# The second copy of 64 token columns: from VectorE to GpSimd for two of three tiles

### What is the reference?

```python
h = tok(x, Wp, bp)                       # (16, 36, 192)
h = layernorm(h + attention(h))          # the norm that the change touches
h = layernorm(h + experts(h))
# layernorm: (x - mean) / sqrt(var + 1e-5) over the 192 features
```

### What does the change do?

For the first two tiles of each group VectorE writes only the 192 columns. GpSimd waits for each of these tiles and copies columns 128 to 191 of `tok_t` to columns 192 to 255, from SBUF to SBUF; this stands in its list behind the split of the experts' weights and ahead of the residual rows of the group. The transposes of these two tiles wait for GpSimd's copies, through a new semaphore. The third tile is as before.

```diff
@@ GpSimd
             lo_part(ffn_lo[:], ffn_hi[:], ffn_f[:], ffn_lo_s, 0)
             for g in range(GROUPS):
+                for t in range(TILES - 1):
+                    rows = tile_rows(t)
+                    pool.wait_ge(tok_s, norms.index(("", g, t)) + 1)
+                    nc.gpsimd.tensor_copy(tok_t[0:rows, t, DIM:256], tok_t[0:rows, t, 128:DIM]).then_inc(twin_s, 1)
                 residual_rows(g, h1_lo_s, B_FFN)
@@ VectorE, normalise_tokens
                 ins = nc.vector.tensor_scalar(tok_t[0:rows, t, 0:DIM], src, mean, rstd, ALU.subtract, ALU.mult)
-                if layer == "":
+                if layer == "" and t == TILES - 1:
                     ins = nc.vector.tensor_scalar(tok_t[0:rows, t, DIM:256], src[:, 128:DIM], mean, rstd, ALU.subtract,
                                                   ALU.mult)
                 ins.then_inc(tok_s, 1)
@@ TensorE, to_features
-                    pe.wait_ge(tok_s, norms.index(("", g, t)) + 1)
+                    if t < TILES - 1:
+                        pe.wait_ge(twin_s, (TILES - 1) * g + t + 1)
+                    else:
+                        pe.wait_ge(tok_s, norms.index(("", g, t)) + 1)
```

More of the change, by code:

```diff
@@ L241, in vit_tower @@
         ld_bias = sem("ld_bias")
-        st_out, zeros_s = sem("st_out"), sem("zeros_s")
+        st_out, zeros_s, twin_s = sem("st_out"), sem("zeros_s"), sem("twin_s")
         zeroed, band_s = sem("zeroed"), sem("band_s")
```

### What does the profiler show before the change?

How to read it: one execution, slowest core, us unless ns; L and a number is a source line. 1 busy time by engine, 2 the same in 40 slices (tenths; PEclk the granted TensorE clock), 3 DMA queues, 4 the chain that set the end, 5 groups by cost and what they waited for, 6 DMA issues and landing times.

```text
span 112.8 us, 3470 instructions
## 1 busy us (share of the span) xinstructions
PE 101.0 (90%) x1349; PEld 90.4 (80%) x1349; DVE 78.4 (69%) x239; ACT 71.1 (63%) x198; POOL 29.8 (26%) x42
## 2 busy tenths in 40 slices
PE   6999799999999999999999999999959868797940
PEld 4698699799898899799988998999958767684910
DVE  0555827983992976508695897987868779988670
ACT  4656949387559974895865659672366456558360
POOL 4002543969941700000393540000004500000000
PEclk9999999999999999999999999999999999999999
DMA  3999999500000000000000000000000000000202
GB/s 75 332 307 349 397 400 381 176 5 0 6 0 9 3 0 6 0 0 6 0 0 0 6 6 0 0 6 0 0 3 6 3 0 0 6 0 0 72 12 79
DMA packets 5179, 7.47 MB, mean 66 GB/s; under 512 B 1324, under 2 KB 3756, under 8 KB 5164
## 3 DMA queue, kind: packets, MB, share of 16 engines
q1 hardware_dynamic: 4796, 6.98, 18.1%
q10 hardware_dynamic: 368, 0.28, 0.8%
HBM read 6.81 MB, written 0.44 MB: 64 GB/s over the span
## 4 chain that ended last, share of the span: by engine, by line
PE 60%; DVE 16%; ACT 7%; DMA 5%; issue 5%; SPq 4%; DVEq 0%; ACTq 0%
PE proj L920 11%; PE outp L1050 7%; PE score L1005 7%; DMA x_f<-x_t 5%; PE proj L905 4%; PE trans L1029 3%; PE outp L884 3%; PE proj L906 3%; PE proj L909 3%; PE proj L912 3%; PE proj L913 3%; SPq L370 2%; PE proj L1067 2%; ACT ln_ln L562 2%; DVE ln_st L733 2%
## 5 line engine op out<-in xcount | busy, mean ns | idle before, releaser
L548 ACT ACTIVATE pt_t<-trans,image_t 108x216 f32<-108x216 f32 (+1 forms) x42 | 14.5, 420 | 1.4 <-PE trans L1029 1.3
L424 POOL TENSOR_TENSOR h_res<-h_hi,bias 128x288 f32<-128x288 f32 x8 | 5.2, 667 | 23.3 <-DVE h_lo L757 23.2
L532 ACT ACTIVATE score<-d_t 128x296 f32<-128x296 f32 (+2 forms) x16 | 6.5, 409 | 6.2 <-DVE d_t L697 6.1
L1005 PE MATMUL score<-k_t,q_t 64*36 64x37 f32 (+1 forms) x416 | 10.3, 196 | 0.0
L1005 PEld LDWEIGHTS score<-k_t,q_t 64*36 64x36 f32 x416 | 9.0, 111 | 1.2 <-issue 0.7
L707 DVE TENSOR_REDUCE sm_t<-score 128x8 f32<-128x288 f32 (+1 forms) x16 | 6.9, 434 | 2.8 <-ACT score L532 2.8
L726 DVE TENSOR_TENSOR x_lo<-outp,x_hi 128x288 fp32r<-128x288 f32 x12 | 5.4, 451 | 4.9 <-ACT x_hi L555 4.8
L694 DVE TENSOR_REDUCE mx_t<-score 128x8 f32<-128x296 f32 (+2 forms) x16 | 7.1, 443 | 2.4 <-PE score L1013 1.3
L920 PE MATMUL proj<-wv_hi,h_hi 128*108 128x384 f32 (+1 forms) x24 | 8.2, 344 | 0.2 <-DVE wv_hi L659 0.2
L508 ACT ACTIVATE q_t<-proj 128x288 f32<-128x288 f32 x12 | 4.9, 412 | 5.2 <-PE proj L913 5.0
L562 ACT ACTIVATE ln_ln<-ln_mv,const 108x1 f32<-108x1 f32 (+1 forms) x12 | 3.5, 293 | 7.4 <-DVE ln_mv L736 7.4
(11 more groups left out here) (192 smaller groups left out, 337.0 us busy)
## 6 DMA issues: line engine op xcount, KB each, us to landing
wqk_f<-w_qk SPq DMA_DIRECT2D x2, 512.0 KB, 8.0
ffn_f<-f_w SPq DMA_DIRECT2D x1, 1024.0 KB, 12.4
x_f<-x_t SPq DMA_DIRECT2D x2, 432.0 KB, 6.0
wv_f<-w_v SPq DMA_DIRECT2D x1, 768.0 KB, 7.2
x_f<-x_t SPq DMA_DIRECT2D x4, 144.0 KB, 3.1
wo_f<-w_out SPq DMA_DIRECT2D x1, 576.0 KB, 9.4
wqk_f<-w_qk SPq DMA_DIRECT2D x2, 256.0 KB, 5.1
x_f<-x_t SPq DMA_DIRECT2D x1, 288.0 KB, 4.7
```

The lines of the kernel that those rows point to most:

```text
L548: nc.scalar.activation(pt_t[:, n % 2, 0:tiles, :, i], trans[0:ROWS, 0:tiles, :, 0:TOK], ACT.Copy, scale=image_t[:, i:i + 1]).then_inc(spli ...
L1005: ins = nc.tensor.matmul(s[64 * h:64 * h + TOK, im, 0:width], q, k_t[rows, n % QK_RING, im, 0:width], start=(kind == "attn" and im == 0), ...
```

### What were the times without the change?

| what | measured |
|---|---|
| median time of the runs | 115.2 us |
| profiled execution: its time; its span | 115.0 us; 112.8 us |
| TensorE busy | 101.0 us (90%) |
| VectorE busy | 78.4 us (69%) |
| ScalarE busy | 71.1 us (63%) |
| GpSimd busy | 29.8 us (26%) |
| copy of 64 columns on VectorE (line 750), median of 6 | 0.33 us |
| subtraction of 256 columns on GpSimd (line 409), mean | 0.75 us |
| third tile's projection ends, first group; second group | 58.97 us; 81.64 us |
| second tile's deviation ends (line 566), second group | 81.23 us |

### Did it help?

Change in run time: -0.61%.

The kernel after takes 114.21 us, the kernel before 114.7 us beside it (medians of 20 runs each). The ratio is 0.9939, 95% interval 0.9918 to 0.9961: 0.70 us less, between 0.45 and 0.94. The medians are over all runs, while the ratio leaves out those executions of either kernel that fell into a slower state (5 of the 20 of the kernel after). The profiled execution has a span of 111.9 us, before 112.8.

What follows compares the result with a forecast made beforehand. The prediction took TensorE (busy 90%) to bound the kernel over the whole span. Its sum was 115.2 - 0.3 = 114.9 us, with nothing from the first group; it predicted 114.8 us, range 114.0 to 115.6.

Steps and rivals of the forecast that it cites:

- the first group's term: First image group: no gain from VectorE's removed copies and no loss from GpSimd's, so nothing in the sum.
- so nothing is won: First group, third tile's statistics: they start at 59.01 us when the projection ends (58.97), not waiting for VectorE; no gain.
- The second group: Transposes after TensorE's 1.19 us idle: third tile's norm about 0.39 us sooner, transposes and all behind them 0.3 us.
- ScalarE's release of a bank: Second group, line 517: frees a bank the transposes need at 84.08 us, moves up only some 0.3 us.
- The estimate of 0.3 to 0.4 us a copy: First group, GpSimd: 64-column copies after its subtraction ends at 60.19, both done near 60.95, before TensorE's transposes at 61.34.
- The way to a slower kernel: First group: GpSimd copies of 0.75 us end at 61.69, transposes 0.4 us late; without second-group gain, 115.6 us.

### Why was the prediction right, and where it was not?

**The size.** The forecast was 114.8 us against 115.2, about 0.3 to 0.4 us less and no verdict beyond 2%; measured were 114.21 against 114.7, a ratio of 0.9939 (0.70 us less, between 0.45 and 0.94). The direction and the range held. Of the 0.6 us by which the kernel came out under 114.8, 0.5 lie in the base: 115.2 was the median of three runs, and 20 runs gave 114.7. So most of the distance comes from the base and not from the change, and that the time still fell inside the range (114.0 to 115.6) is in part luck. The forecast drop was too small, because the first group's term was put at zero; by the traces it is 0.23 us. The added-up time was 114.9, and the last 0.1 us down to 114.8 had no term of its own.

**The main cause.** VectorE no longer touches the first two tiles' banks a second time, and that acts in two ways, 0.50 us together in the traces. In the first group it hands the second tile's PSUM bank back about 0.24 us sooner (2.12 us behind VectorE's last operation ahead of the norms instead of 2.36), and the next projection of q and k, which writes to this bank, starts 0.25 us sooner: its first matmul began 0.41 us behind the start of the one before it, and now 0.16. The stretch from VectorE's last operation ahead of the norms to the transposes is 0.23 us shorter (4.83 to 4.60). In the second group VectorE comes to the third tile sooner, and the stretch from the first statistics to the transposes is 0.27 us shorter (4.55 to 4.28). With the change in the first group alone only the first stretch shortened (by 0.24 us), with the change in the second group alone only the second (by 0.29).

**The step that failed: "so nothing is won" in the first group.** The forecast looked for a gain through the third tile's statistics alone. They do wait for TensorE, not for VectorE: after the change VectorE stands idle for 0.39 us ahead of them. What was overlooked is that the same removed operation also read the bank. Three banks go round, and the projection of q and k takes those of the first and second tile as soon as the norm signals. Before, the second tile's spare copy ended at 58.53 + 0.34 = 58.87 us and that projection began at 59.13; after, the norm ended at 58.21 and it began at 58.46: 0.26 and 0.25 us behind. The first tile's removed copy gives nothing in this group: the second tile's norm starts 1.63 and 1.64 us into the stretch, and VectorE now waits 0.23 us for its deviation. Two experiments part this from the shorter list. With GpSimd's copies made and VectorE's signal ahead of a spare 0.33 us operation, so that its list was as long as before, the projection began 0.17 us behind the start of the matmul before it; with the signal behind a spare operation on the bank, 0.42 us.

**The second group: right, in size too.** The forecast was 0.3 us, from 0.39 us for VectorE, cut down because ScalarE's release of a bank also has to come sooner. TensorE's idle time ahead of the transposes fell from 1.19 to 0.91 us. With the spare 0.33 us operation behind the signal it was 1.19 again: here the length of VectorE's list counts. The third tile's norm came 0.38 us sooner in the stretch, as forecast. ScalarE's operation that frees the bank came only 0.28 us sooner, since the one ahead of it now begins 0.10 us behind the end of TensorE's own projection for it (0.39 us before). The forecast had named this operation and projection as the limit and taken 0.3 us. That this ScalarE operation (line 517 of the kernel before) ends the wait is read from the traces, where the transposes start 0.09 to 0.11 us behind it in all seven, while VectorE's third copy ends 0.20 or 0.21 us ahead of them in five and 0.31 or 0.32 us in the two with the shorter list. In those five the two ends keep a fixed distance, so for them the copy isn't excluded; no run took it away.

**GpSimd: right that it is off the path.** The estimate of 0.3 to 0.4 us a copy was too high: one takes 0.24 us by itself, two in succession 0.41. They end 0.44 us ahead of the first group's transposes and 1.85 us ahead of the second's. The way to a slower kernel, copies of 0.75 us that hold the transposes up, did not come about. With GpSimd's copies added and VectorE's kept, the time was that of the kernel before (ratio 0.9990, interval 0.9959 to 1.0020).

**Open.** The compared runs' mean span fell by 0.53 us (112.54 to 112.01), which fits the 0.50 us, and the interval of the measured drop (0.45 to 0.94 us) holds it too. The device time beyond the span is also smaller, 2.00 us in the mean against 2.16. It is 1.79 and 1.77 us in the kernels with the change in one group alone, and 2.02 us in the kernel with GpSimd's copies added and VectorE's kept, which gains nothing in either stretch; so these tenths can't be credited to the bank or the list. What makes it differ between kernels that do the same at their ends was not tried; it is why the kernel with the change in the first group alone measures 0.67 us faster where its span is only 0.28 us shorter.

### What carries over to other kernels?

An operation that reads a PSUM bank can cost time in two places: on its engine's list, and on the bank's next user. Here the second showed in the first group and the first in the second group, 0.23 and 0.27 us. When one is taken away or moved to a copy in SBUF, follow both the engine's next step and the semaphore on which the bank is handed back. A short gap that the trace puts down to "issue" ahead of a matmul that writes to a recycled bank is worth comparing with the end of the bank's last reader.

### What did the runs show of the hardware?

- A copy of 108 x 64 float32 values from SBUF to SBUF on VectorE took 0.20 us with GpSimd idle, but 2.28 us when it began 0.13 us behind a GpSimd subtraction of 2.36 us: it was held until that one ended, and the kernel took 116.5 us for it. Beside the same subtraction, VectorE's tensor_scalar from PSUM kept its 0.33 us (the kernel before) and a tensor_reduce from SBUF too (the kernel with this spare operation behind the signal). The Trainium skill says in "SBUF — State Buffer", section "Who interferes with whom", that a copy in a two-port mode and a GpSimd instruction exclude each other for a whole instruction, whoever is first, and that tensor_reduce is never held up on trn2; these numbers agree with both, though the profile doesn't show the mode of a copy. Moving the second copy to an SBUF source on VectorE thus cost more than it saved, and of the two engines GpSimd is the better one for it here.
- The granted clock of TensorE was lower in the tail of the kernel after, and the tail took as long. The windows view, from the second group's transposes to the last output transfer, before and after (length, busy time of each engine, granted clock, DMA share, GB/s):

```profile
84.17:110.64 26.47, 20.75 (x298) 17.46 (x298) 21.18 (x78) 15.24 (x51) 2.79 (x4) 1.00 0.04 11
```

```profile
83.25:109.71 26.46, 22.06 (x298) 18.93 (x298) 21.17 (x78) 15.34 (x51) 2.79 (x4) 0.93 0.04 11
```

TensorE was busy 1.31 us longer at a mean clock of 0.93, and the stretch was 26.46 us against 26.47: here its time had slack. The kernel before had such a clock as well in other runs (mean over the span from 0.971 to 1.0), so it is not the change's.
